# State-space stage: carried recurrence and a logistic weight in place of a rescaled sum and a reciprocal

**Profiler page.** The page is one execution under the profiler, slowest core; times in us unless marked ns, Lnnn a source line. Parts: engine busy times, 40 slices in busy tenths (PEclk is TensorE's granted clock), DMA queues, the critical chain, the costliest instruction groups (busy, mean ns, idle before and its releaser), DMA issues. The chain is left out here.

```text
span 3672.9 us, 67588 instructions
## 1 busy us (share of the span) xinstructions
PE 2435.5 (66%) x18068; PEld 1504.3 (41%) x18076; DVE 2013.5 (55%) x4737; ACT 1270.0 (35%) x2448; POOL 1778.4 (48%) x1719
## 2 busy tenths in 40 slices
PE   2555558968888869999999754344213342299990
PEld 1333336746666623333333222122112332289980
DVE  2222222338888846666666558887866887011114
ACT  0111113326666524444444255555531110022220
POOL 6777750013333323333333156666633777577772
PEclk9777779979999979999999876666555555555565
DMA  1111100011000030000000011221110000244445
GB/s 28 24 25 25 25 18 17 21 33 30 4 0 0 1 132 0 0 0 0 0 0 0 5 57 57 80 80 58 57 69 9 26 26 25 67 127 127 127 119 138
DMA packets 195166, 150.32 MB, mean 41 GB/s; under 512 B 123143, under 2 KB 167205, under 8 KB 189955
## 3 DMA queue, kind: packets, MB, share of 16 engines
q1 hardware_dynamic: 117868, 90.86, 8.2%
q0 software_dynamic: 30720, 29.62, 3.2%
q10 hardware_dynamic: 46487, 28.82, 2.8%
HBM read 104.63 MB, written 46.73 MB: 41 GB/s over the span
## 5 line engine op out<-in xcount | busy, mean ns | idle before, releaser
L168 POOL DMA_INDIRECT gath<-in_emb,rows_now x384 | 395.6, 1030 | 128.5 <-issue 128.5
L2284 POOL DMA_INDIRECT ys_dram<-y,to x320 | 314.6, 983 | 128.6 <-issue 93.7
L1020 POOL TENSOR_TENSOR hid<-up,wide 126x512 f32<-126x512 f32 (+1 forms) x96 | 121.4, 1265 | 482.2 <-PE ps_d L1293 452.7
L1196 ACT ACTIVATE gate<-ps_g 128x512 f32<-128x512 f32 (+2 forms) x352 | 210.2, 597 | 380.4 <-PE ps_u L1265 288.6
L1950 POOL DMA_INDIRECT xs_dram<-rows,slot_now x256 | 266.3, 1040 | 114.7 <-issue 113.8
L1265 PE MATMUL ps_u<-xw,w 64*128 64x512 f32 x512 | 282.5, 642 | 0.0
L1264 PE MATMUL ps_g<-flt,w 64*128 64x512 f32 x512 | 282.2, 641 | 0.0
L1129 DVE TENSOR_TENSOR hid<-ps_u,gate 128x512 f32<-128x512 f32 x256 | 173.2, 686 | 163.0 <-ACT gate L1196 134.0
L2267 DVE COPY y<-ps_y 128x256 f32<-128x256 f32 x80 | 34.0, 424 | 255.5 <-PE ps_y L2316 254.9
L293 PE MATMUL ps_t<-ident,ys 128*128 128x128 f32 x64 | 17.4, 427 | 234.7 <-DVE ys L244 234.7
L1293 PE MATMUL ps_d<-hid,w 128*64 128x512 f32 x512 | 171.9, 617 | 0.0
(11 more groups left out here) (397 smaller groups left out, 6976.2 us busy)
## 6 DMA issues: line engine op xcount, KB each, us to landing
Bb<-bc_dram SPq DMA_DIRECT2D x16, 1024.0 KB, 4.7
Cb<-bc_dram SPq DMA_DIRECT2D x16, 1024.0 KB, 6.5
w<-in_moe_w ACTq DMA_DIRECT2D x160, 96.0 KB
w<-in_moe_w SPq DMA_DIRECT2D x160, 96.0 KB
xs_dram<-pad SPq DMA_DIRECT2D x8, 1320.0 KB, 13.9
x<-xs_dram SPq DMA_DIRECT2D x80, 132.0 KB
bc_dram<-bc ACTq DMA_DIRECT2D x32, 256.0 KB, 2.0
got<-ys_dram SPq DMA_DIRECT2D x16, 512.0 KB, 5.3
```

Of the source, the lines that this page charges most:

```text
L168: pool.indirect_dma_start(gath[:, b, n, t, :], None, a[f"emb{n + 2}"], bass.IndirectOffsetOnAxis(ap=rows_now[:, b, n, t:t + 1], axis=0), b ...
L1020: pool.tensor_tensor(hid[r, j], up[r, j], wide_s[r, j], ALU.mult).then_inc(s["hid_p"], 1)
L1196: act.activation(gate[r, j % 4], ps_g[r, (j + b) % 2], ACT.Silu).then_inc(s["gated"], 1)
L2284: pool.indirect_dma_start(ys.rearrange("p t d -> (p t) d"), bass.IndirectOffsetOnAxis(ap=to[:, b, t:t + 1], axis=0), y[:, b, t, :], None, ...
```

**Old kernel.**

| what | value |
|---|---|
| time, median of 3 runs | 3676.5 us (3674.95 to 3678.1) |
| profiled execution | 3674.67 us, span 3672.9 us |
| PE (TensorE) busy | 2435.5 us (66% of the span) |
| DVE (VectorE) busy | 2013.5 us (55%) |
| ACT (ScalarE) busy | 1270.0 us (35%) |
| POOL (GpSimd) busy | 1778.4 us (48%) |
| VectorE's first instruction of the state-space stage | 2080.08 us from the start of the span |
| VectorE's first instruction of the next stage | 2784.61 us |

**Task.**

```python
delta = jax.nn.softplus(dl @ W_dt + b_dt)
A = -jnp.exp(A_log)

def _selective_scan(u, delta, A, Bm, Cm, Dv):
    dA = jnp.einsum('bld,dn->bldn', delta, A)
    dB_u = jnp.einsum('bld,bld,bln->bldn', delta, u, Bm)
    shifted = jnp.concatenate([dA[:, 1:], jnp.zeros_like(dA[:, :1])], axis=1)
    e = jnp.exp(jnp.flip(jnp.cumsum(jnp.flip(shifted, axis=1), axis=1), axis=1))
    x = jnp.cumsum(dB_u * e, axis=1) / (e + 1e-12)
    y = jnp.einsum('bldn,bln->bld', x, Cm)
    return y + u * Dv
...
y = y * jax.nn.swish(res)
return y @ W_out
```

**Change tried.** The sum of `dB_u * e` divided by `e` is written as a recurrence: `e` is now `exp(A * delta)` for one token, zero at a sequence's first, and one scan with `e` as its factor carries the state from token to token. The division by `e + 1e-12` becomes a weight `w`, the logistic function of `A * S + ln(1e12)`. `Bb * u`, the scan, `* w`, `* Cb` and the addition to `Y` are all on VectorE, in five instructions over 128x2048 for each live state, and GpSimd keeps only the square root of the norm. The residue of softplus (three GpSimd instructions for each of four pieces) becomes two VectorE instructions for each piece, and the logarithm moves to the head of the next step. `delta * u` is one VectorE instruction over 128x2048. `S`, `Y` and the list have one buffer in place of two, and `u` two in place of three; the steps start at -2 in place of -3, and the sums and the list of a chunk are made in the same step as its loop. On TensorE the transpose of the live-state list's candidates stands ahead of the next chunk's projections, and the rest of the list's products between them. The loop over live states has its first four passes outside the nested loops.

The diff, without declarations of semaphores and with the unchanged or merely renamed parts left out:

```diff
         half = sb("half6", [P, TC])
-        keep = sb("keep6", [P, SC, LEN])
...
-        u = sb("u6", [DI, 3, SC, LEN])
+        u = sb("u6", [DI, 2, SC, LEN])
...
-        rest = sb("rest6", [DI, 2, LEN])
         delta = sb("delta6", [DI, SC, LEN])
-        S = sb("S6", [DI, 2, SC, LEN])
-        Y = sb("Y6", [DI, 2, SC, LEN])
+        S = sb("S6", [DI, SC, LEN])
+        Y = sb("Y6", [DI, SC, LEN])
         last_c = sb("last_c6", [NS, SC])
         least = sb("least6", [DI, 1])
...
-        STEPS = range(-3, CHUNKS + 1)
+        STEPS = range(-2, CHUNKS + 1)
 
...
+            with eng.Fori(0, GROUP) as near:
+                with eng.If(near < count):
+                    body(row, near, done)
+            with eng.If(count > GROUP):
+                with eng.Fori(1, NS // GROUP) as mid:
+                    with eng.If(mid * GROUP < count):
+                        with eng.Fori(0, GROUP) as near:
+                            k = mid * GROUP + near
+                            with eng.If(k < count):
+                                body(row, k, done)
 
...
-            def products(ch):
-                def one(row, k, done):
...
-            def residue(n):
-
-                for p in range(PIECES):
...
-            for ch in STEPS:
-                if there(ch + 3):
-                    roots(ch + 3)
-                if there(ch):
-                    products(ch)
-                if there(ch + 2):
-                    residue(ch + 2)
+            for n in range(CHUNKS):
+                roots(n)
 
         @block.scalar
...
@@ -1530,18 +1495,23 @@
             act.wait_ge(s["consts"], 2)
             act.activation(A[:], A[:], ACT.Exp).then_inc(s["consts"], 1)
 
+            def logs(n):
+                for p in range(PIECES):
+                    need(act, "ey_read", n * PIECES + p + 1)
+                    act.activation(lw[:, two(p)], lw[:, two(p)], ACT.Ln).then_inc(s["lw_ready"], 1)
+
             def skip_term(n):
 
+                need(act, "yg_ready", n * PIECES)
+                need(act, "u_out", (n + 1) * PIECES)
+                act.activation(Y[:], u[:, n % 2], ACT.Copy, scale=chan[:, 6:7]).then_inc(s["y_ready"], 1)
+
+            def convolved(n):
+
                 need(act, "yg_ready", (n - 1) * PIECES)
-                need(act, "u_out", (n + 1) * PIECES)
-                act.activation(Y[:, n % 2], u[:, n % 3], ACT.Copy, scale=chan[:, 6:7]).then_inc(s["y_ready"], 1)
...
@@ -1571,16 +1541,14 @@
 
             def powers(ch):
                 def one(row, k, done):
-                    kit.hold(act, s["acol_ready"], done + k + 1)
+                    state = act.value_load(row[0:1, bass.ds(k, 1)], min_val=0, max_val=NS - 1)
 
                     kit.hold(act, s["e_free"], done + k + 1)
-                    act.activation(e[:], S[:, ch % 2], ACT.Exp, scale=acol[:]).then_inc(s["e_ready"], 1)
-                    act.drain()
-
-                    kit.hold(act, s["r_free"], done + k + 1)
-                    act.activation(r[:], e[:], ACT.Ln, bias=tiny[:])
-                    act.drain()
-                    act.activation(r[:], r[:], ACT.Exp, scale=-1.0).then_inc(s["r_ready"], 1)
+                    act.activation(e[:, :, 1:LEN], delta[:, :, 1:LEN], ACT.Exp, scale=A[:, bass.ds(state, 1)]).then_inc(s["e_ready"], 1)
+
+                    need(act, "delta_free", ch + 1)
+                    kit.hold(act, s["w_free"], done + k + 1)
+                    act.activation(w[:], S[:], ACT.Sigmoid, scale=A[:, bass.ds(state, 1)], bias=guard[:]).then_inc(s["w_ready"], 1)
 
                 live_states(act, ch, one)
                 act.sem_inc(s["todo_read"], 1)
...
@@ -1593,48 +1561,47 @@
                     act.activation(xt[:, n % 3, q, :, 3:LEN + 3], ps_t[:], ACT.Copy).then_inc(s["xt_out"], 1)
 
             def sizes(n):
+
+                act.drain()
                 for p in range(PIECES):
                     need(act, "dt_done", n * PIECES + p + 1)
-                    need(act, "rest_ready", (n - 1) * PIECES + p + 1)
                     need(act, "delta_free", n)
                     act.activation(ey[:, two(p)], ps_z[p % 2][:], ACT.Abs, bias=chan[:, 5:6])
                     act.activation(delta[:, two(p)], ps_z[p % 2][:], ACT.Relu, bias=chan[:, 5:6]).then_inc(s["z_out"], 1)
                     act.drain()
-                    act.activation(ey[:, two(p)], ey[:, two(p)], ACT.Exp, scale=-1.0).then_inc(s["ey_ready"], 1)
-                act.drain()
-                for p in range(PIECES):
-                    act.activation(lw[:, two(p)], ey[:, two(p)], ACT.Ln, bias=1.0).then_inc(s["lw_ready"], 1)
+                    act.activation(ey[:, two(p)], ey[:, two(p)], ACT.Exp, scale=-1.0)
+                    act.drain()
+                    act.activation(lw[:, two(p)], ey[:, two(p)], ACT.Identity, bias=1.0).then_inc(s["ey_ready"], 1)
 
             for ch in STEPS:
+                if there(ch):
+                    logs(ch)
+                    skip_term(ch)
                 if there(ch + 1):
-                    skip_term(ch + 1)
-                if there(ch + 2):
-                    convolved(ch + 2)
+                    convolved(ch + 1)
                 if there(ch):
                     gates(ch)
-                if there(ch + 2):
-                    mixes(ch + 2)
+                if there(ch + 1):
+                    mixes(ch + 1)
                 if there(ch):
                     powers(ch)
-                if there(ch + 3):
-                    tokens(ch + 3)
                 if there(ch + 2):
-                    sizes(ch + 2)
+                    tokens(ch + 2)
+                if there(ch + 1):
+                    sizes(ch + 1)
 
...
             dve.tensor_copy(index[:], index_i[:])
             dve.drain()
 
-            def norm(n):
-
-                need(dve, "xt_done", n * 2)
+            def means(n):
+
                 for q in range(2):
                     tiles = slice(8 * q, 8 * q + 8)
                     rows = H[:, n * TC + 8 * q:n * TC + 8 * q + 8, :].rearrange("p (h i) d -> p i h d", h=2)
                     dve.tensor_reduce(st[:, 0, tiles].rearrange("p (i h) -> p i h", h=2), rows, AX_X, ALU.add)
                 dve.drain()
                 dve.tensor_scalar(st[:, 1], st[:, 0], 1.0 / D, None, ALU.mult)
+
+            def norm(n):
+
+                need(dve, "xt_done", n * 2)
                 dve.drain()
                 for q in range(2):
                     tiles = slice(8 * q, 8 * q + 8)
...
                     dve.tensor_tensor(rows, rows, ps_z[g][:].rearrange("p a l -> p (a l)").rearrange("p (t d) -> p t d", d=D), ALU.add).then_inc(s["h_out"], 1)
 
...
-            def sums(n):
+            def sizes(n):
...
+                for p in range(PIECES):
+                    need(dve, "ey_ready", n * PIECES + p + 1)
+                    dve.scalar_tensor_tensor(ey[:, two(p)], lw[:, two(p)], -1.0, ey[:, two(p)], ALU.add, ALU.subtract).then_inc(s["ey_read"], 1)
+                dve.drain()
+                for p in range(PIECES):
+                    dve.tensor_tensor(delta[:, two(p)], delta[:, two(p)], ey[:, two(p)], ALU.subtract)
+                if there(n - 1):
+                    add(n - 1)
+                dve.drain()
+                for p in range(PIECES):
+                    need(dve, "lw_ready", n * PIECES + p + 1)
+                    dve.tensor_tensor(delta[:, two(p)], delta[:, two(p)], lw[:, two(p)], ALU.add)
+                dve.drain()
+
+            def sums(n, pieces):
+                for j in range(2 * pieces[0], 2 * pieces[-1] + 2):
+                    done = dve.tensor_tensor_scan(S[:, j, LEN - 2::-1], keep[:, 1:LEN], delta[:, j, :0:-1], 0.0, ALU.mult, ALU.add)
+                return done
+
+            def alive(n):
+
+                dve.tensor_copy(last_c[:], last[NS:2 * NS, n % 2])
+                dve.tensor_reduce(least[:], delta[:, :, LEN - 1], AX_X, ALU.min)
+                dve.drain()
+                dve.tensor_scalar(cand[:], A[:], least[:], None, ALU.mult).then_inc(s["cand_ready"], 1)
                 need(dve, "y_ready", n + 1)
-                for p in range(PIECES):
-                    need(dve, "rest_ready", n * PIECES + p + 1)
-                    dve.tensor_tensor(delta[:, two(p)], delta[:, two(p)], lw[:, two(p)], ALU.add)
-                    dve.drain()
-                    d = dve.tensor_tensor(u[:, n % 3, two(p)], delta[:, two(p)], u[:, n % 3, two(p)], ALU.mult)
-                    for j in (2 * p, 2 * p + 1):
-                        w = dve.tensor_tensor_scan(S[:, n % 2, j, LEN - 2::-1], keep[:, 0, 1:LEN], delta[:, j, :0:-1], 0.0, ALU.mult, ALU.add)
-                d.then_inc(s["du_ready"], 1)
-                w.then_inc(s["delta_free"], 1)
-                dve.drain()
-
-            def alive(n, meanwhile):
-                dve.tensor_copy(last_c[:], last[NS:2 * NS, n % 2])
-                dve.tensor_reduce(least[:], S[:, n % 2, :, LEN - 2], AX_X, ALU.min)
-                dve.drain()
```

(167 more changed lines are left out.)

**After the run.** Change in run time: -4.6%.

The changed kernel takes 3508.46 us (median; 3505.43 to 3513.31), where the kernel before took 3676.27 us in the same runs: a ratio of 0.9544, 95% interval 0.9528 to 0.9561, or 168 us less.

What follows compares the result with a forecast made beforehand. VectorE was taken to set the stage's pace: from about 2137 us, eight chunks at 69.5 us, less 12, plus some 4, put the last gate near 2685 us, saving about 90 us: 3587 us, range 3558 to 3625 us.

Steps and rivals of the forecast that it cites:

- the main mechanism: In the loop, GpSimd's large products hold VectorE up: its product averages 4.85 us, against 2.29 us with GpSimd idle.
- The cost of a live state: In the loop, four products at 2.29 us, a scan at 4.42 us and gaps: 15.2 us, where it took 19.8 us.
- the cost of a chunk: From gate to gate in the stage, 68 to 70 us estimated, where a chunk cost about 74 us.
- The 9 us and the 5 us: Per chunk: two live states save about 9 us; pieces of sizes moved onto VectorE add some 5 us.
- The chain: Logarithm, list, load and TensorE's output product now stand in one chain; counted within the 68 to 70 us a chunk.
- The fill: Ahead of the first gate: first chunk's sizes followed directly by its own loop, no other chunk prepared between; the larger part.
- The 12 us taken off for the last two chunks: At the stage's end: the last two chunks need no norm, so 12 us less than eight chunks at 69.5 us.
- The way it might have ended on the other side: VectorE waits every chunk for ScalarE's sizes and loads: 84 us a chunk, about 3702 us; slower by over 0.2%: chance 0.05.

**Why the prediction was wrong.**

The direction and the main mechanism were right; the size was not. The prediction was 3587 us, with a range of 3558 to 3625 us, a saving of 89 us; the kernel took 3508 us and saved 168 us.

- **Main cause of the outcome.** VectorE sets the pace of the state-space stage, and GpSimd's elementwise work held it up. With two GpSimd products for each live state added to the changed kernel, on spare tiles that nobody reads, it took 128 us more, and VectorE's busy time in the stage grew by 124.0 us, as much as the stage did. Moving only the products of the old kernel from GpSimd to VectorE took 46 us off, although VectorE then had two more of them for each state; putting two of the changed kernel's products back on GpSimd added 59 us, hand-overs included. The prediction named this and read it from the right place: the same product took 4.85 us in the mean and 2.29 us where GpSimd was idle. It is the largest cause that a run shows by itself, and not the whole: on top of the moved products the flat loop took another 21 us off the old kernel, and 98 us came with the rest of the change (see the end of this section).
- **The cost of a live state** was put at 15.2 us: four products at 2.29 us, a scan at 4.42 us and gaps. Measured: 15.04 us from one state's first product to the next one's, and 15.6 us in the mean of all 16 with the waits ahead of the first products. Right.

```profile
2157.97 2.29 DVE L1712 TENSOR_TENSOR V<-u,Bb 128x2048 f32<-128x2048 f32 x1 [2.00 <-DMA Bb<-bc_dram]
...
2173.01 2.29 DVE L1712 TENSOR_TENSOR V<-u,Bb 128x2048 f32<-128x2048 f32 x1 [0.74 <-issue]
```

- **The step that failed** is the cost of a chunk. It was put at 68 to 70 us: the old 74 us, less 9 us for two live states, plus 5 us for softplus's steps that move onto VectorE, and with a logarithm, the list, the load and TensorE's output product that "now stand in one chain". From first to last gate a chunk took 59.6 us. For these seven chunks the prediction's own sum gives 474.5 us (seven at 69.5 us, less 12 us for the last two); they took 417.5 us, and these 57 us are most of the miss of 79 us. The 9 us and the 5 us came as forecast: over the four chunks behind the first gate the loop cost 8.7 us less for each chunk and the new steps of softplus 5.0 us more. What the sum put at nothing is GpSimd's hold on everything else that VectorE does. It counted the two large products of the loop alone; the smaller instructions outside the loop were held up too, and became shorter at the same shape. Additions of the logarithm, small scans and gate products, before (2150 to 2900 us) and after (2080 to 2620 us), with busy time and mean:

```profile
L1694 DVE TENSOR_TENSOR_SCAN S<-keep,delta 128x255 f32<-128x255 f32 x61 | 55.8, 955 | 0.0
L1690 DVE TENSOR_TENSOR delta<-delta,lw 128x512 f32<-128x512 f32 x30 | 36.2, 1207 | 13.5 <-ACT Y L1537 8.8 <-POOL lw L1516 4.7
L1747 DVE TENSOR_TENSOR V<-Y,G 128x512 f32<-128x512 f32 x32 | 26.2, 876 | 42.0 <-issue 42.0
```

```profile
L1673 DVE TENSOR_TENSOR_SCAN S<-keep,delta 128x255 f32<-128x255 f32 x64 | 38.6, 662 | 0.1
L1731 DVE TENSOR_TENSOR V<-Y,G 128x512 f32<-128x512 f32 x32 | 20.0, 687 | 12.6 <-issue 12.6
L1668 DVE TENSOR_TENSOR delta<-delta,lw 128x512 f32<-128x512 f32 x32 | 20.0, 686 | 0.7
```

  With the norm's subtraction beside them, these fell from 72.1 to 44.5 us in the four chunks behind the first gate, 6.9 us a chunk, and the idle time ahead of the gate by 3.8 us a chunk (the point on the branches below). Each of these four chunks had taken 75.8 us and took 60.4 us. That GpSimd is what had made them longer is read from the traces: two small scans took 5.52 us beside one of its products and 1.26 us elsewhere. Softplus's residue was not put back on GpSimd alone.
- **The chain was no term of its own.** In the second chunk the output product runs on TensorE from 2190.16 to 2193.95 us and the logarithm on ScalarE until 2194.38 us, while VectorE is at softplus's steps until 2196.31 us: its own work covers both.

```profile
2190.16 3.79 PE L1772 MATMUL ps_z<-w_out,V 128*128 128x64 f32 x32 [0.55 <-DVE V L1731]
2191.94 2.44 ACT L1501 ACTIVATE lw<-lw 128x512 f32<-128x512 f32 x4 [4.67 <-DVE ey L1659]
```

  The list does stand in the chain, and the change's order on TensorE keeps its wait away: with the transpose behind the four projections again the kernel took 32 us more.
- **The branches were overlooked.** At the last gate the idle ahead of it was 5.19 us before and 1.87 us after; over all eight gates it fell from 42.0 to 12.6 us. The prediction left it inside the old 74 us a chunk; it is the price of the three-deep loop nest, whose skipped passes VectorE walks through with nothing else to do. The old nest in the changed kernel added 41 us; the flat loop in the old pipeline, with the products on VectorE, took 21 us off.
- **The fill** was right in kind and sized too small. The prediction's numbers put the first gate near 2208 us, some 49 us sooner; it came at 2188.81 us, and the stage's start to its first gate fell by 62.2 us (176.9 to 114.7 us). No second chunk is prepared ahead of the first loop any more. These 13 us belong to the miss too; of what is left of it, 6.0 us is an earlier start of the stage, which the change does not touch. The 12 us taken off for the last two chunks came to 5 us (58.0 and 57.7 us, against 60.3 us for the others).
- **The way it might have ended on the other side** was that VectorE waits in every chunk for ScalarE's part of softplus or for the loads, having no second buffers. VectorE waited for that part in the first chunk alone (20.0 us in four waits); in the second chunk ScalarE had finished it at 2246.27 us, 2.8 us before the gate. The waits for the load of B were 12.4 us in the whole stage, in three of 16 states.

What stays open: between the old kernel with products on VectorE and a flat loop (3606.56 us) and the changed kernel (3508.46 us) lie 98 us. In the two traces 53 us of it stand ahead of the first gate (167.8 against 114.7 us) and 42 us in the seven chunks (459.0 against 417.5 us). In those chunks VectorE's busy time fell by 18.2 us (383.1 to 364.9 us) and its idle time by 23.4 us, of which 14.0 us was waiting for TensorE's output product (14.4 to 0.4 us). How the 42 us split between the residue taken off GpSimd, the product that the recurrence saves and the order on TensorE was not tried, and that the 53 us are the chunk no longer prepared ahead is argued from the order of the work and not shown by a run.

**What to carry to other kernels.**

Where the pace-setting engine is VectorE, compare the mean of one of its instructions with the shortest of the same shape; if they differ, look for GpSimd in the same stretch, and count GpSimd's work there as VectorE's: here a GpSimd product of 4.50 us cost VectorE 4.0 us, so that handing products to it shared almost nothing. Do so for all of VectorE's instructions in that stretch, and not for the largest alone. Idle time put down to "issue" ahead of the same line in every pass of a loop is worth a look at the branches that stand before it, and what another engine does meanwhile belongs into a sum only if it outlasts the work that the pace-setter has of its own.

**What the runs showed of the hardware.**

In these traces GpSimd's product and VectorE's scan run one after the other. With the products back on GpSimd, a product of 4.50 us and a scan of 4.42 us, begun 0.3 us apart, took 8.78 us together (2235.23 to 2244.01 us), almost their sum. In the kernel before, the large scan was never held up (4.42 us in the mean), and so the trace had looked as if scans were exempt; the small ones there were not:

```profile
2499.90 5.52 DVE L1694 TENSOR_TENSOR_SCAN S<-keep,delta 128x255 f32<-128x255 f32 x2
2499.98 4.89 POOL L1496 TENSOR_TENSOR Bb<-u,Bb 128x2048 f32<-128x2048 f32 x1
```

Two such scans take 1.26 us together elsewhere. The Trainium skill (SBUF — State Buffer, "Who interferes with whom") says that a VectorE instruction with two SBUF inputs contends with a GpSimd instruction that reads SBUF, that the shared ports are an exclusive lock, and that the order of issue decides who is blocked. The trace agrees: the scan, begun 0.3 us behind GpSimd's product, took 8.48 us in place of 4.42 us, and beside GpSimd's product of two spare tiles, whose result nothing reads, a scan took 8.43 us.

A pass of the nest that is skipped is dear: after two live states the old nest passes over eight (two, three and three), the flat loop over two and one branch, and the idle ahead of the gate is 5.21 us against 1.5 us, an estimate of 0.7 us for each of the five passes more. The Trainium skill (Advanced Engine Details and Errata, "Control Flow Timing") gives about 108 ns for a compare-and-branch; an estimate from that page would be 0.5 us for five of them; measured are 3.7 us, so a skipped pass costs more here than that one instruction.
